# One merged attention loop with its work redistributed among the engines

## The edit

- The norm's gamma is multiplied into the weights of Q, K and V, and beta @ W is added to their biases, once at the start. V's bias goes through Wo into the output bias. In the loop the transposed x is split straight from PSUM into high and low parts.
- V is computed for both halves at once, for two of four token tiles at a time, from high and low parts (24 products of 256 columns a batch instead of 32 of 128 in full float32); ScalarE copies it out instead of VectorE.
- VectorE makes only the first guess of the inverse square root; GpSimd does the Newton steps and the shift.
- `st` and `sm` have 3 banks each (4 and 2 before); the query scores run two jobs ahead of the key scores.
- The gates are computed with the gate weights as the stationary operand in four column groups, and transposed back.
- Weights and indices of the token lists are written by VectorE, not GpSimd; many tasks stand at other n.

```diff
-ST_BANKS, MX_BANKS = 4, 2
+ST_BANKS, MX_BANKS = 3, 3
+LEAD = 2
-QK_AT = (5, 8)
+QK_AT = ((7, 9), (5, 8))
-CHAIN_AT = (14, 15, 16, 17)
-SHIFT_AT = 18
-X1_AT = (18, 19)
+X1_AT = (17, 18, 19)
+GUESS_AT = 13
-X1_COLUMNS_AT = (2, 4)
+FIRST_X1_COLUMNS_AT = 19
+MORE_X1_COLUMNS_AT = 2
-BEFORE_AT = 9
-POSITIONS_AT = 10
+BEFORE_AT = 10
+POSITIONS_AT = 11
...
+            def chain(b, post, more_x):
+                pool.wait_ge(ln_step, guessed_at(b)).then_inc(wait_apart, 1)
+                for k in range(NEWTON):
+                    nc.gpsimd.tensor_tensor(t1, scale, scale, ALU.mult).then_inc(newton_step, 1)
+                    nc.gpsimd.tensor_tensor(t1, t1, var, ALU.mult).then_inc(newton_step, 1)
+                    nc.gpsimd.tensor_scalar(t1, t1, -0.5, 1.5, ALU.mult, ALU.add).then_inc(newton_step, 1)
+                    nc.gpsimd.tensor_tensor(scale, scale, t1, ALU.mult).then_inc(newton_step, 1)
...
-            for a, wts in enumerate((wq_s, wk_s)):
-                nc.scalar.copy(wqk_hi[:, a, :, :], wts[:, :, :]).then_inc(w_high, 1)
-            def high_part(b, g, c):
-                act.wait_ge(gen_free, g + c + 1)
-                nc.scalar.copy(xnt_hi[:, c, :], xnt[:, c, :]).then_inc(xnt_high, 1)
+            for hi, wts in ((wqk_hi[:, 0], wq_s), (wqk_hi[:, 1], wk_s), (wv_hi, wv_s)):
+                for c in range(DC):
+                    nc.scalar.activation(hi[:, c, :], wts[:, c, :], ACT.Identity, bias=0.0, scale=gam[:, c:c + 1]
+                                         ).then_inc(w_high, 1)
+            def high_part(g, c):
+                act.wait_ge(gen_ready, g + c + 1)
+                nc.scalar.copy(xnt_hi[:, c, :], pg[:, :]).then_inc(xnt_high, 1)
+            def v_out(j, g):
+                act.wait_ge(gen_ready, g + 1)
+                v = pg[:, :].rearrange("p (t a h d) -> p a t h d", t=2, a=2, h=HH)
+                for half in range(2):
+                    ins = nc.scalar.copy(vaug[:, half, 2 * j:2 * j + 2, :, 0:DH], v[:, half])
+                ins.then_inc(gen_free, 1)
...
-            def xnt_out(g, c):
-                nc.vector.tensor_scalar(xnt[:, c, :], pg[:, :], gam[:, c:c + 1], bet[:, c:c + 1],
-                                        ALU.mult, ALU.add).then_inc(gen_free, 1)
+                nc.vector.tensor_tensor(xnt_lo[:, c, :], pg[:, :], xnt_hi[:, c, :].bitcast(F32), ALU.subtract
+                                        ).then_inc(gen_free, 1)
...
-            def project_v(half, g):
+            def project_v(j, g):
-                for t in range(NT):
+                for t in range(2):
+                    tokens = slice((2 * j + t) * P, (2 * j + t + 1) * P)
                     for c in range(DC):
-                        ins = nc.tensor.matmul(pg[:, t * P:(t + 1) * P], xnt[:, c, t * P:(t + 1) * P],
-                                               wv_s[:, c, half * P:(half + 1) * P],
+                        for n, (lhs, rhs) in enumerate(((xnt_hi, wv_hi), (xnt_hi, wv_lo), (xnt_lo, wv_hi))):
+                            ins = nc.tensor.matmul(pg[:, t * D:(t + 1) * D], lhs[:, c, tokens], rhs[:, c, :],
...
-                        ins = nc.tensor.matmul(po[:, t * E:(t + 1) * E], x1T[:, t, c * P:(c + 1) * P],
-                                               wg_s[:, c, :], start=(t == 0 and c == 0), stop=(c == DC - 1),
+                        ins = nc.tensor.matmul(po[VW * t:VW * (t + 1), 0:P], wg_s[:, c, :], x1T[:, t, c * P:(c + 1) * P],
+                                               tile_position=(0, VW * t))
+            def gates_to_rows(k):
+                nc.tensor.transpose(po[:, 0:P], gT[:, :], idf[:, :]).then_inc(po_ready, 1)
...
-                pe.wait_ge(sm_free, UJOBS * un + n + 1)
+                pe.wait_ge(sm_free, UJOBS * un + earlier_use(n, MX_BANKS))
...
+                for n in range(LEAD):
+                    query(n)
                 pe.wait_ge(max_in, 16 * (un + 1))
                 for n in range(UJOBS):
...
                     key_scores(un, half, n)
-                        query_scores(un + 1, 1 - half, n)
+                    query(n + LEAD)
                 if ahead:
-                    transpose_max(un + 1, neg)
+                    transpose_max(un + 1, max_gen(g, half, more))
                 values(un, half, 1, po_at(b, post, f"v{half}1"))
-                if more:
-                    project_v(half, neg + 1)
+                if half and more:
+                    project_v(0, g + 3)
```

More of the change, by code:

```diff
@@ L50, with earlier_use @@
 GEN = sum(STEP_GEN)
-FULL_STEP = ("a11", "b1", "c0", "c1", "v00", "a00", "v01", "a01", "d0", "b0", "d1", "g", "pos", "v10", "a10", "v11")
+FIRST_GEN = PROLOGUE_GEN - 1
+FULL_STEP = ("a11", "b1", "c0", "c1", "v00", "a00", "d0", "v01", "a01", "d1", "gT", "b0", "g", "pos", "v10", "a10",
+             "v11")
 FIRST_STEP = ("v00", "a00", "v01", "a01", "b0", "v10", "a10", "v11")
[L54 to L58, removed]
-QK_AT = (5, 8)
+LAST_STEP = ("a11", "b1", "c0", "c1", "d0", "d1", "gT", "g", "pos", "count")
+POST_STEPS, FIRST_POST_STEPS = 36, 3
+LEAD = 2
+QK_AT = ((7, 9), (5, 8))
 PV_AT = 13
 HEADS_AT = 15
[L63 to L69, removed]
-CHAIN_AT = (14, 15, 16, 17)
-SHIFT_AT = 18
-X1_AT = (18, 19)
-X1_MORE_AT = (0, 1)
-MORE_HEADS_AT = 1
-X1_COLUMNS_AT = (2, 4)
[L77 to L81, removed]
-BEFORE_AT = 9
-POSITIONS_AT = 10
-RANKS_AT = 10
-SLOTS_AT = 11
-TOTALS_AT = 12
[L87 to L91, removed]
+VALUES_LEFT_AT = 0
+LAST_HEADS_AT = 1
+X_AT = (2, 3)
+LAST_COLUMNS_AT = 4
+ROWS_AT = (6, 8)
+FIRST_X1_COLUMNS_AT = 19
+MORE_HEADS_AT = 1
+MORE_X1_COLUMNS_AT = 2
+COLUMNS_AT = 5
+GATES_AT = 4
+GATE_ROWS_AT = 6
+POSITIONS_AT = 11
+X1_AT = (17, 18, 19)
+X1_MORE_AT = 0
+EXPONENTIALS_AT = 10
+STATS_AT = (0, 1, 2, 6)
+LAST_HEADS_OUT_AT = 3
+PARTS_AT = (4, 5)
+MEANS_AT = 7
+ROWS_OUT_AT = (8, 10)
+ROW_STATS_AT = (9, 11)
+ROW_MEANS_AT = 12
+GUESS_AT = 13
+HEADS_OUT_AT = 17
+MORE_HEADS_OUT_AT = 3
+HIGHEST_AT = 8
+DIFFERENCES_AT = 9
+BEFORE_AT = 10
+RANKS_AT = 11
+TOTALS_AT = 12
+SLOTS_AT = 13
+SHARES_AT = 14
+MASKS_AT = 15
+RANK_SHARES_AT = 16
+WEIGHTS_AT = 18
+RANK_SLOTS_AT = 19
+def earlier_use(n, banks):
+    before = [m for m in range(n) if m % banks == n % banks]
+    if before:
+        return before[-1] + 1 + banks
+    return max(m for m in range(UJOBS) if m % banks == n % banks) + 1 - UJOBS + banks
 def score_jobs(first_wide):
@@ L302, in attention, with x_stats_at, guessed_at, qk_gen @@
         CONSTS = 11
-        LISTS_CONSTS = 19
+        LISTS_CONSTS = 20
         WEIGHTS = 9
-        LN_STEPS = 2 * NT + RSQRT_STEPS
+        LN_STEPS, LN_MORE = 2 * NT + RSQRT_STEPS, 2 * NT + 3
+        NEWTON_STEPS = 4 * NEWTON + 1
         DMA_SCATTERS = 16 * NT * TOPK
+        def x_stats_at(b):
+            return 2 * LN_STEPS + LN_MORE * b
+        def guessed_at(b):
+            if isinstance(b, int) and b > B - 3:
+                return 2 * LN_STEPS + LN_MORE * (B - 2) + 3 * (b - (B - 3))
+            return 2 * LN_STEPS + LN_MORE * (b + 1)
+        def qk_gen(g, half):
+            return g + (0 if half else 3)
+        def max_gen(g, half, more):
+            return qk_gen(g, half) + 2 if more else g + 1
         @block.sync
@@ L373, in step @@
                 un = 2 * b + half
-                g = PROLOGUE_GEN + GEN * b + half * STEP_GEN[0]
+                g = FIRST_GEN + GEN * b + half * STEP_GEN[0]
                 if half and post:
@@ L387, in step @@
                 if more or half == 0:
-                    load_max(g + (2 if half == 0 else 0) + 2 if more else g, 1 - half)
+                    load_max(max_gen(g, half, more), 1 - half)
                 if more:
@@ L538, in _ @@
                 for a in range(2):
-                    split(0, half, a, 2 + 3 * half + a)
+                    split(0, half, a, 2 + 2 * half + a)
             pool.wait_ge(gen_ready, 2).then_inc(wait_apart, 1)
+            pool.wait_ge(ln_step, 2 * LN_STEPS).then_inc(wait_apart, 1)
             normalise(1, xt)
             lists_setup()
+            pool.wait_ge(bo_ready, 1)
             def step(b, half, post, more, more_x):
-                g = PROLOGUE_GEN + GEN * b + half * STEP_GEN[0]
+                g = FIRST_GEN + GEN * b + half * STEP_GEN[0]
                 if more:
                     for a in range(2):
-                        split(b + 1, half, a, g + (2 if half == 0 else 0) + a)
-                if more_x and half == 0:
-                    normalise(b + 2, xt)
+                        split(b + 1, half, a, qk_gen(g, half) + a)
                 if half == 0:
+                    if post or more_x:
+                        chain(b, post, more_x)
+                    if more_x:
+                        normalise(b + 2, xt)
                     add_bias(b)
+                    if post:
+                        prepare_lists(b - 1)
                 if half and post:
@@ L592, in project_out @@
                 else:
-                    nc.scalar.activation(qf[:, 1, :], pg[:, :], ACT.Identity, bias=bk_s[:, half:half + 1],
```

(112 more changed lines are left out.)

233 lines of the change are left out of this document (127 added, 106 removed).

## The program it belongs to

```python
xn = (x - mu) * rsqrt(var + 1e-05) * gamma + beta
q, k, v = xn @ Wq.T + bq, xn @ Wk.T + bk, xn @ Wv.T + bv        # 16 heads of 16
attn = softmax(where(causal, q @ k.T * scale + rel, -inf))
out = (attn @ v) @ Wo.T + bo
x = layernorm(x + out)
gate = x @ W_gate;  kth = top_k(gate, 2)[0][..., -1:]
mask = softmax(where(gate >= kth, gate, -inf))
h = relu(x @ W1[e] + b1[e]);  y = h @ W2[e] + b2[e]
x = layernorm(x + mean_e(y * mask[e]))
```

## Baseline

| what | value |
|---|---|
| time, median of 3 runs | 1212.38 us (1211.62 to 1213.57) |
| the profiled execution: time / span | 1215.63 us / 1213.5 us |
| PE, DVE, ACT, POOL busy over the span | 1009.2, 624.8, 560.2, 492.2 us |
| window 300 to 360 us: PE, DVE, ACT, POOL busy | 53.35, 38.25, 28.82, 18.90 us |
| window 360 to 420 us: PE, DVE, ACT, POOL busy | 54.64, 39.44, 29.81, 20.40 us |
| granted TensorE clock, same two windows | 1.00, 0.94 |
| window 600 to 660 us (end of attention): PE busy | 34.19 us |
| window 660 to 1214 us (experts): PE busy, matmuls | 455.70 us, 3708 |
| exponentials (ACT), 120 to 480 us | 210 of 596 ns |
| maxima (DVE) 128x512 / 128x384 / 128x128 | 684 / 552 / 280 ns |

### Its profile

The page is one execution under the profiler, slowest core; times in us unless marked ns, Lnnn a source line. Parts: engine busy times, 40 slices in busy tenths (PEclk is TensorE's granted clock), DMA queues, the critical chain, the costliest instruction groups (busy, mean ns, idle before and its releaser), DMA issues. The chain is left out here.

```text
span 1213.5 us, 23722 instructions
## 1 busy us (share of the span) xinstructions
PE 1009.2 (83%) x7493; PEld 824.4 (68%) x7493; DVE 624.8 (51%) x1592; ACT 560.2 (46%) x1084; POOL 492.2 (41%) x637
## 2 busy tenths in 40 slices
PE   6768999989889898988872299989989999999930
PEld 1335666666666666656541299989989999999930
DVE  5456575757666675657532143445444353444314
ACT  2204554454444544444431155555555565555515
POOL 5142222433234143403133365555544656555533
PEclk9968999999999999989885599999999999999975
DMA  6174535453644444354141342434344232222236
GB/s 143 50 143 117 127 87 137 62 139 72 154 87 102 115 105 112 60 115 88 47 145 36 96 114 43 101 56 105 53 104 105 48 74 43 44 44 44 44 72 231
DMA packets 73204, 111.13 MB, mean 92 GB/s; under 512 B 10560, under 2 KB 56128, under 8 KB 69952
## 3 DMA queue, kind: packets, MB, share of 16 engines
q1 hardware_dynamic: 51696, 85.52, 28.4%
q0 software_dynamic: 17296, 20.79, 10.6%
q10 hardware_dynamic: 4160, 4.19, 1.0%
HBM read 67.42 MB, written 40.70 MB: 89 GB/s over the span
## 5 line engine op out<-in xcount | busy, mean ns | idle before, releaser
L605 ACT ACTIVATE probs<-st 128x512 f32<-128x512 f32 x320 | 189.2, 597 | 136.5 <-PE st L1126 127.1
L755 DVE TENSOR_REDUCE mx<-sm 128x1 f32<-128x512 f32 (+2 forms) x384 | 183.2, 506 | 87.7 <-PE sm L1113 85.6
L1542 ACT ACTIVATE hT<-ph,b_s 128x256 f32<-128x256 f32 x296 | 124.6, 474 | 138.5 <-PE ph L1477 137.2
L1491 PE MATMUL py<-w_hi,hT_hi 128*128 128x256 f32 x592 | 173.0, 292 | 18.6 <-issue 15.4
L1477 PE MATMUL ph<-xT_hi,w_hi 128*128 128x256 f32 x592 | 168.7, 285 | 1.0 <-DVE xT_lo L1589 1.0
L1491 PE MATMUL py<-w_lo,hT_hi 128*128 128x256 f32 x592 | 169.5, 286 | 0.0
L1491 PE MATMUL py<-w_hi,hT_lo 128*128 128x256 f32 x592 | 169.3, 286 | 0.0
L1477 PE MATMUL ph<-xT_lo,w_hi 128*128 128x256 f32 x592 | 168.3, 284 | 0.0
L1477 PE MATMUL ph<-xT_hi,w_lo 128*128 128x256 f32 x592 | 168.0, 284 | 0.0
L1610 DVE TENSOR_TENSOR hT_lo<-hT,hT_hi 128x512 fp32r<-128x512 f32 x148 | 101.5, 689 | 126.8 <-ACT hT_hi L1545 126.6
L1113 PE MATMUL sm<-ks,qs 112*128 112x512 f32 (+3 forms) x512 | 161.8, 379 | 0.0
(11 more groups left out here) (178 smaller groups left out, 1811.5 us busy)
## 6 DMA issues: line engine op xcount, KB each, us to landing
scratch_qk<-early SPq DMA_DIRECT2D x32, 512.0 KB, 2.8
early<-in_w SPq DMA_DIRECT2D x16, 1024.0 KB, 5.6
qs<-scratch_qk SPq DMA_DIRECT2D x32, 256.0 KB, 3.8
ks<-scratch_qk SPq DMA_DIRECT2D x32, 256.0 KB, 5.9
early<-in_x SPq DMA_DIRECT2D x8, 512.0 KB, 5.3
qs<-scratch_qk SPq DMA_DIRECT2D x32, 128.0 KB, 4.5
ks<-scratch_qk SPq DMA_DIRECT2D x32, 128.0 KB, 5.1
xb<-in_x SPq DMA_DIRECT2D x8, 512.0 KB, 6.5
```

The costliest lines, as they stand in the source:

```text
L605: nc.scalar.activation(probs[:, q, JOBS * (pair % 2) + j, :], st[n % ST_BANKS][:, :], ACT.Exp).then_inc(st_free, 1)
L755: ins = nc.vector.tensor_reduce(mx[:, 2 * pair + a, t:t + 1], bank[:, at:at + cols], AX.X, ALU.max)
L1491: ins = nc.tensor.matmul(py[h][:, 0:D], lhs[:, f, cols], rhs[e % 2][:, f, :], start=(f == 0 and n == 0), stop=(f == FC - 1 and n == 2))
L1542: nc.scalar.activation(hT[:, f, :], ph[i][:, f % 2, :], ACT.Relu, bias=b1_s[:, e, f:f + 1], scale=1.0).then_inc(h_ready, 1)
```

## A guess before measuring

The prediction took TensorE to bound the attention loop: 8 x 4.5 = 36 us less, against 4 us for the prologue and 2 us for the clock, about 30 us less, 1182 us, range 1164 to 1203.

## Measured

The edit saved 3.7% of the run time.

| | before | after |
|---|---|---|
| median (4 runs each) | 1212.62 us | 1165.96 us |
| range | 1211.62 to 1213.57 us | 1160.41 to 1172.39 us |
| profiled execution: time / span | 1215.63 / 1213.5 us | 1172.39 / 1170.6 us |

The ratio is 0.9625, 95% interval 0.9595 to 0.9655: 46.7 us less. The profiled execution after is the slowest of its four, which matters for the stage table: the experts' code is the same in both, so its 4.6 us more do not come from an edit there.

The account below looks back on a forecast made before the run.

Parts of the forecast that it names:

- What bounds the loop: Attention loop up to about 628 us: TensorE bounds it; its idle time and own work can give 4.5 us a batch.
- TensorE's work: Attention loop: new V products take 3.0 instead of 4.1 us a batch, gates halve from 1.85; together 1.9 us a batch.
- The waits: TensorE in the loop: some 4 us a batch less waiting, 1.4 more for exponentials, net 2.6 us a batch.
- That the 9.7 us wait for the counts (of the token lists) is won by places in the schedule: Loop, 120 to 540 us: counts one step ahead of an earlier VectorE help remove 25 of 33 us of TensorE waits.
- The Newton chain on GpSimd: Attention loop: 14 GpSimd steps of 0.28 us, 4 us, covered by values and four score pairs, about 5 us.
- The prologue: Before the loop: 4 us longer for bias products, six scaled weight parts and a product for the output bias.
- The clock: Whole kernel: 2 us lost to a slightly lower granted clock when TensorE idles less.
- The rival that was named: Loop: ScalarE falls behind, TensorE waits 5 to 6 us a batch more for exponentials, about 1220 us; slower given 0.06.

## Looking back

### Why the prediction was right in direction and short in size

**The main cause.** The kernel took 46.7 us less, for two reasons. A batch in which the clock did not fall (a clean batch) went from 67.26 to 62.82 us, some 35 us for eight. And the clock fell less often: five batches in the middle took 15.2 us more than five clean ones before, 1.7 after. The parts that carry most of both are the query scores' third bank with two jobs of lead, and the Newton steps of the inverse square root taken off VectorE. With both put back the changed kernel took 1210.3 us; with only lead and banks put back 1178.9, with only the Newton steps put back 1167.2, against 1166.0. Singly they cost 12.9 and 1.3 us, together 44.3. Either one alone keeps the clock: 4.0 us of full clock are lacking in the loop with bank and lead alone, 2.2 with the Newton steps off VectorE alone, and 24.6 with neither. Five batches took 346.5 us with neither, 15.9 of it missing clock, which leaves 66.1 a batch, 3.3 more than a clean one of the changed kernel.

That 1210.3 us is also the time of the kernel before (ratio 1.0001) is a balance and does not show that these two parts are all. V and gates put back as well made it 1225.2 us, so those two are worth some 15 us there, and what then was left of the change (folded norm, V copied out by ScalarE, other places of tasks) cost 15 us over the kernel before. In the run with both put back the Newton steps also began two jobs later than when lead and banks alone were put back, so part of the 44.3 us may be their place and not VectorE's load.

**What bounds the loop: right.** The prediction took TensorE's idle time and own work as what there is to win in a batch, and 4.5 us a batch from them. A clean batch gained 4.4. (It put the eight batches at 549 us, though eight times its 68 are 544; the loop took 530.5. That did not enter the sum.) That the two numbers are so close is in part luck, as the next two steps show.

**TensorE's work: right in kind, over-sized.** It put 1.9 us a batch on the new V products and gates (its own terms, 4.1 less 3.0 and half of 1.85, add up to 2.0). With V back in full float32 a clean batch took 0.7 us more, with the old gates 0.6 us: 1.3. V's 2.05 us were read as a duration; from its first product to the next matmul it was 1.89, and the new one takes 1.53. (The kernel issues 16 full float32 products a batch for V; the trace lists them as 32 instructions.)

**The waits: right in kind, over-sized.** It expected 4.0 us a batch less for VectorE and 1.4 more for the exponentials, net 2.6. TensorE's idle time in a clean batch fell from 7.0 to 5.4 us, by 1.6. The wait for the exponentials grew from 0.6 to 0.8 us only. New in the batch are 1.0 us for ScalarE's x1 rows (the rows of the first layernorm) and 0.8 us for the read of the positions, which the sum did not have. The 1.3 us of work and the 1.6 us of idle time leave 1.5 of the 4.4 us that no single run names. It is time in which TensorE counts as busy: that fell from 60.3 to 57.4 us in a clean batch, and with lead and banks put back it rose by 0.8 us, though the products were the same.

**That the 9.7 us wait for the counts (of the token lists) is won by places in the schedule: not borne out.** In the changed kernel that wait is gone from the same stretch, but 4.8 us for the read of the positions stand in its place. With the positions product two jobs later in the kernel before, that wait went too and the time did not move (ratio 1.0017): the 9.7 us came back as 7.1 for a query bank and 3.7 for the read. VectorE was late, and the place only decides what TensorE waits for.

**The Newton chain on GpSimd: under-sized.** Its 14 steps were put at 0.28 us each, 4 us, and called covered. In the loop they start 0.38 us apart and the chain takes 5.2 us (300.65 to 305.88 us). ScalarE, idle for the last 0.15 us before it, starts its first x1 row at 306.00, and TensorE waits 1.05 us for those rows:

```profile
300.65 0.20 POOL L521 TENSOR_TENSOR rt<-rs 128x8 f32<-128x8 f32 x1 [0.62 <-DVE rs L145]
301.03 0.20 POOL L523 TENSOR_TENSOR rt<-rt 128x8 f32<-128x8 f32 x1 [0.18 <-POOL rt L521]
...
305.65 0.23 POOL L533 TENSOR_SCALAR shift<-rt 128x4 f32<-128x4 f32 x1 [0.19 <-POOL rt L530]
...
306.00 0.60 ACT L704 ACTIVATE x<-res,shift,rs 128x256 f32<-128x256 f32 x1 [0.15 <-POOL shift L533]
```

**The prologue: right.** 4 us longer was forecast, 3.7 measured.

**The clock: the step that failed.** "2 us for a slightly lower granted clock when TensorE idles less" has the wrong sign, and no run shows a clock that falls because TensorE idles less. Over the loop the granted clock rose from 0.95 to 0.99. Over five batches the time above five clean ones fell from 15.2 to 1.7 us; over the whole loop the missing clock fell from 26.2 to 6.6 us. The window rows before already had it: the granted clock was 0.94 in the stretch of 360 to 420 us and 1.00 in that of 300 to 360, in a loop that repeats the same work. The Trainium skill, page "TensorE: Matmul & The Clock Gate", section "Part 1: The HAM clock gate (the "warmup" mystery)", says that "the default state is throttled, and activity releases the throttle". By it a TensorE that idles less should keep its clock, and the traces agree for the loop as a whole, with the 0.95 and 0.99 above. For a single bunch of waits they do not decide: behind 2.8 us of waits within 5.4 the values product took 3.83 us at one place, and 2.36, its time at full clock, behind the same waits a batch earlier.

The sum with the measured terms: eight batches of 4.4 us are 35 us, and 12 us are left of the loop's 46.7 for the clock. The five batches in the middle alone show 13.5 us of clock, and the whole loop lacks 19.6 us less of it, so the first and last batches, which hold less work, must have gained less than 4.4 each. After the loop 4.4 us were gained, and in the prologue 3.7 and in the experts, whose code is the same, 4.6 lost.

**The rival that was named** (ScalarE falls behind with three x1 rows at the end of half 0) is there in small: 6.4 us of waits for x1 rows in 420 us, and 5.9 for exponentials instead of 3.4, about 0.4 a batch more where the rival had 5 to 6. It did not decide.

**What stays open.** That the falls of the clock go with TensorE's waits is shown by putting lead, banks and Newton steps back (24.6 us of clock lacking against 2.2). What settles a single fall is not shown. In the kernel before, the same five waits, 2.8 us in all, stand at five ends of a half 0, with a fall behind three of them; with lead, banks and Newton steps put back, four waits of 3.1 to 3.2 us in all stand at six such ends, with a fall at three. In that kernel the clock fell also behind the counts of half 1 (a values product of 3.97 us), where the waits just before, 1.16 and 0.26 us, are the same as in the kernel with lead and banks alone put back, which keeps its clock. Open too is why V and the old gates each cost 12 to 13 us in the medians where the loops grow by 4 and 6 us. Banks and lead were not tried apart, nor was the place of the Newton steps apart from the engine that does them.

### What to carry to other kernels

When the engine that sets the time waits for another in short bunches, look at its granted clock behind them: the waits may cost more than their length. Here, with lead, banks and Newton steps put back, five batches took 21.8 us longer than with lead and banks alone, and 15.9 of that was missing clock. Read the clean period (the shortest repeat of the loop) and the mean period apart, and check their difference against the granted clock; here it was 15.2 us in five batches, with 14.9 us of clock lacking. Undo such parts one by one and also together, with the places of all tasks kept: buffers ahead of a late engine and work taken off that engine can cover for each other. Here they were worth 12.9 and 1.3 us alone and 44.3 together. Moving the one wait in the schedule only renamed it.

### What was not expected of the hardware

- The clock fell to 1.2 GHz behind bunches in which no single wait was longer than 1 us (0.71, 0.28, 0.21, 0.97, 0.63 us, with work between), and the same bunch, two times of five, had no fall behind it.
- A VectorE step on 128x8 elements took 0.80 us instead of 0.16, beside a GpSimd operation with two inputs (298.75 to 300.04 us); it ended 0.02 us after it:

```profile
298.75 1.29 POOL L503 TENSOR_TENSOR early<-early 128x512 fp32r<-128x512 f32 x1 [0.18 <-POOL early L501]
...
299.26 0.80 DVE L141 TENSOR_SCALAR rt<-mv 128x8 f32<-128x8 f32 x1
```

The Trainium skill, page "SBUF — State Buffer", section "SBUF: two separate sides", describes a port pair that VectorE and GpSimd share, taken for a whole instruction by whichever starts first; on VectorE's side only operations in a two-port mode or with two SBUF inputs use it. The trace agrees with the waiting, as 298.75 + 1.29 is 300.04 and 299.26 + 0.80 is 300.06; in which mode this one-input step ran, no run here shows.

- GpSimd's small steps started 0.38 us apart in the loop and 0.28 in the experts' end; in the loop each waits for the step before through a separate wait, 0.18 us of idle time by the trace.
